# A four-layer attention and feed-forward kernel: rounded rows without a bound, a joint maximum for two score groups, and a new order of work

## What was changed

The rounded rows of layer d are turned as ScalarE leaves them; the piece that bounded them to 127 in magnitude on VectorE and its buffer go. The maxima of the first two score groups of layer a, which lie side by side in PSUM, are taken by one instruction. Banks are assigned anew, and so are the waits that belong to them. The constants are loaded in two parts. TensorE's dummy products are now products of a matrix of ones, half as many to a call, and three calls stand ahead of its first real work. The order of pieces in the prelude and in the loop is new on TensorE, ScalarE, GpSimd and VectorE; those of the loop on TensorE and VectorE are shown.

```diff
...
-        d_yc = sb("d_yc", [P, 2, P])
...
-        rows_a_at, proj_a_at, values_a_at = B0[:, 0:2 * P], M0[:, :], PT[:, 0:P]
-        scores_a_at = (SC[:, 0:512], SC[:, 512:1024], M0[:, :], M1[:, :])
-        weights_a_at, heads_a_at, back_a_at = (PT, B0, M0, B0), PT, B0
-        out_rows_a_at, out_a_at = PT[:, 0:P], M1[:, 0:P]
-        rows_b_at, sim_at, ffn_at = M0[:, 0:P], M1[:, :], M0[:, 0:P]
-        rows_c_at, queries_c_at, keys_c_at, values_c_at = M1[:, 0:P], M0[:, 0:P], B0[:, 0:P], M1[:, 0:P // 2]
-        weights_c_at, heads_c_at = (B0, M1), PT[:, 0:HEADS * VW]
-        out_rows_c_at, out_c_at = M1[:, 0:P], B0[:, 0:P]
-        rows_d_at, product_d_at = B0[:, 0:P], M1[:, 0:P]
...
+        rows_a_at, proj_a_at, values_a_at = M0[:, 0:2 * P], M0[:, :], B0[:, 0:P]
+        scores_a_at = (SC[:, 0:512], SC[:, 512:1024], M1[:, :], M0[:, :])
+        weights_a_at, heads_a_at, back_a_at = (PT, B0, M1, M0), PT, M1
+        out_rows_a_at, out_a_at = B0[:, 0:P], PT[:, 0:P]
+        rows_b_at, sim_at, ffn_at = M1[:, 0:P], M1[:, :], M1[:, 0:P]
+        rows_c_at, queries_c_at, keys_c_at, values_c_at = PT[:, 0:P], M1[:, 0:P], PT[:, 0:P], M0[:, 0:P // 2]
+        weights_c_at, heads_c_at = (B0, M0), B0[:, 0:HEADS * VW]
+        out_rows_c_at, out_c_at = PT[:, 0:P], B0[:, 0:P]
+        rows_d_at, product_d_at = M0[:, 0:P], PT[:, 0:P]
...
-            sp.dma_start(const[:, :], table).then_inc(S["first_loaded"], 16)
+            sp.dma_start(const[:, 0:C_COS], table[:, 0:C_COS]).then_inc(S["first_loaded"], 16)
             at(0, load_x)
             at(0, load_ctx)
+            sp.dma_start(const[:, C_COS:C_ALL], table[:, C_COS:C_ALL]).then_inc(S["table_loaded"], 16)
...
-            pe.wait_ge(S["setup_pool"], 4)
-            pe.wait_ge(S["first_loaded"], FIRST_LOADED)
+            pe.wait_ge(S["ones_ready"], 1)
 
 
             def first_turns():
+                pe.wait_ge(S["setup_pool"], 4)
+                pe.wait_ge(S["first_loaded"], FIRST_LOADED)
...
             def warm(n, by):
 
                 freed(pe, by)
-                for _ in range(n):
-                    pe.transpose(H[:, 512:512 + P], ident, ident)
+                for _ in range(n // 2):
+                    pe.matmul(H[:, 512:512 + P], ones[:, :], ones[:, :], start=True, stop=True)
...
-                pe.wait_ge(S["d_yc_ready"], t + 1)
-                freed(pe, by, ("xct_ready", 1, 1, t + 6), ("c_kbd_ready", 1, 1, t + 5), ("c_ptcopy", 2, 1, t + 2),
-                      ("a_o_ready", 1, 1, t + 5), ("a_ptcopy", GROUPS, 4, t + 5), ("x3_ready", 1, 1, t + 1),
+                pe.wait_ge(S["d_yr_ready"], t + 1)
...
-                pe.transpose(rows_d_at, d_yc[:, t % 2, :], ident).then_inc(S["d_ytr"], 1)
+                pe.transpose(rows_d_at, d_yr[:, t % 2, :], ident).then_inc(S["d_ytr"], 1)
...
+            warm(4, by=())
+            warm(4, by=())
+            warm(4, by=())
             first_turns()
-            rows_a(0, by=())
-            project_a(0, by=("first_ready", 1))
+            warm(4, by=())
+            warm(4, by=())
+            rows_a(0, by=("first_ready", 1))
...
 
             for s in range(5, STEPS):
+                at(s - 5, experts, 3)
+                at(s - 3, weights, 0)
+                at(s - 5, experts, 4)
+                at(s - 3, weights, 1)
+                at(s - 6, scores_c)
+                at(s - 3, weigh, 0)
+                at(s - 3, weights, 2)
+                at(s - 3, weigh, 1)
+                at(s - 3, weights, 3)
+                at(s - 3, weigh, 2)
                 at(s - 5, experts, 5)
                 at(s - 3, weigh, 3)
                 at(s - 5, experts, 6)
+                at(s - 5, experts, 7, (0,))
                 at(s - 3, heads_back_a)
+                at(s - 5, experts, 7, (1,))
                 at(s - 5, values_c)
-                at(s - 5, experts, 7, (0,))
                 at(s - 3, output_rows_a)
-                at(s - 5, experts, 7, (1,))
+                at(s - 5, feed_forward)
+                at(s - 3, output_a)
                 at(s - 6, weights_c, 0)
-                at(s - 3, output_a)
-                at(s - 5, feed_forward)
+                at(s - 8, product_d)
+                at(s - 6, weights_c, 1)
+                at(s - 4, hidden, 0)
+                at(s - 6, weigh_c, 0)
+                at(s - 3, rows_b)
+                at(s - 4, hidden, 1)
+                at(s - 3, similarities)
+                at(s - 2, rows_a)
+                at(s - 6, weigh_c, 1)
+                at(s - 5, rows_c)
+                at(s - 2, project_a)
+                at(s - 5, queries_c)
+                at(s - 6, output_rows_c)
+                at(s - 4, experts, 0, (0,))
+                at(s - 7, rows_d)
+                at(s - 2, values_a)
                 at(s - 3, keys_c)
-                at(s - 4, hidden, 0)
-                at(s - 6, weights_c, 1)
-                at(s - 6, weigh_c, 0)
-                at(s - 4, hidden, 1)
-                at(s - 3, rows_b)
-                at(s - 6, weigh_c, 1)
-                at(s - 2, rows_a)
-                at(s - 3, similarities)
-                at(s - 4, experts, 0, (0,))
-                at(s - 8, rows_d)
-                at(s - 2, project_a)
                 at(s - 4, experts, 0, (1,))
-                at(s - 5, rows_c)
-                at(s - 2, values_a)
-                at(s - 6, output_rows_c)
-                at(s - 5, queries_c)
-                at(s - 6, output_c)
                 at(s - 4, experts, 1)
                 at(s - 2, scores)
+                at(s - 6, output_c)
                 at(s - 4, experts, 2)
-                at(s - 4, experts, 3)
-                at(s - 2, weights, 0)
-                at(s - 4, experts, 4)
-                at(s - 2, weights, 1)
-                at(s - 2, weigh, 0)
-                at(s - 2, weights, 2)
-                at(s - 5, scores_c)
-                at(s - 8, product_d)
-                at(s - 2, weigh, 1)
-                at(s - 2, weights, 3)
-                at(s - 2, weigh, 2)
...
-                wait(act, S["d_yc_ready"], t - 1)
+
+                wait(act, S["d_ytr"], t - 1)
...
+            pool.memset(ones[:, :], 1.0).then_inc(S["ones_ready"], 1)
...
             def largest(t, g):
-                dve.wait_ge(S["a_score"], GROUPS * t + g + 1)
-                wait(dve, S["a_exp"], GROUPS * (t - 2) + g + 1)
-                dve.tensor_reduce(a_nmax[:, t % 2, GROUP * g:GROUP * (g + 1)],
-                                  scores_a_at[g].rearrange("p (h k) -> p h k", k=P),
-                                  AX_X, ALU.max, negate=True).then_inc(S["a_max"], 1)
+
+                n = 2 if g == 0 else 1
+                dve.wait_ge(S["a_score"], GROUPS * t + g + n)
+                wait(dve, S["a_exp"], GROUPS * (t - 2) + g + n)
+                of = SC[:, :] if g == 0 else scores_a_at[g]
+                dve.tensor_reduce(a_nmax[:, t % 2, GROUP * g:GROUP * (g + n)], of.rearrange("p (h k) -> p h k", k=P),
+                                  AX_X, ALU.max, negate=True).then_inc(S["a_max"], n)
 
             def sums_a(t):
...
-            def bounded_d(t):
-                dve.wait_ge(S["d_yr_ready"], t + 1)
-                wait(dve, S["d_ytr"], t - 1)
-                dve.tensor_scalar(d_yc[:, t % 2, :], d_yr[:, t % 2, :], ROUND + QMAX, ROUND - QMAX, ALU.min, ALU.max)\
-                    .then_inc(S["d_yc_ready"], 1)
...
 
             for s in range(5, STEPS):
-                at(s - 6, mean_d)
+                at(s - 4, expert_weights, 7)
+                at(s - 5, largest_c)
+                at(s - 4, weighted, 0)
+                at(s - 2, sums_a)
+                at(s - 6, amax_d)
+                at(s - 2, heads_a)
                 at(s - 4, weighted, 1)
                 at(s - 3, pairs_rest)
+                at(s - 4, add_x2)
                 at(s - 2, add_x1)
-                at(s - 4, add_x2)
+                at(s - 4, stats_c)
                 at(s - 2, stats_b)
-                at(s - 4, stats_c)
+                at(s - 4, mean_c)
                 at(s - 2, mean_b)
-                at(s - 4, mean_c)
                 if s - 2 < TILES + 4:
                     variances(s - 2)
                 at(s - 3, pairs_second)
                 if s - 2 < TILES + 2:
                     shifts(s - 2)
                 at(s - 3, threshold)
+                at(s - 6, scale_d)
                 at(s - 3, expert_weights, 0)
-                at(s - 7, bounded_d)
+                at(s - 6, inverse_d)
                 at(s - 3, expert_weights, 1)
-                at(s - 6, amax_d)
+                at(s - 6, factor_d)
+                at(s - 7, result)
+                at(s, stats_a)
+                at(s - 2, pair_sums_here, 5)
                 at(s - 5, sums_c)
-                at(s - 6, scale_d)
+                at(s, mean_a)
                 at(s - 5, heads_c)
-                at(s - 6, inverse_d)
-                at(s, stats_a)
-                at(s - 6, factor_d)
```

(251 more changed lines are left out.)

171 lines of the change are left out of this document (45 added, 126 removed).

## What the kernel has to compute

```python
x = x + attention(layernorm(x), ctx)        # a: 16 heads of 8, rotary positions, softmax over 128 keys
x = x + experts(layernorm(x))               # b: below
x = x + attention_strided(layernorm(x), ctx)# c: 16 heads of 8, keys at stride 1, 2, 4 or 8, biases
x = x + int8_product(layernorm(x), rhs)     # d: below

# b: 8 heads, 1,024 experts = 32 x 32 keys
sim = q . keys                              # two lists of 32 for each head
scores = s1[top 16][:, None] + s2[top 16]   # the 16 largest sums are kept
out = sum(gelu(x_norm . down) * relu(score) * up)   over the kept experts of each head

# d: rows and columns scaled to 127 by their largest magnitude
lhs_scale = maximum(max(abs(lhs), axis=2), 1e-12) / 127
q_lhs = clip(round(lhs / lhs_scale), -127, 127)
acc = q_lhs @ q_rhs                         # exact integers
out = acc * lhs_scale * rhs_scale
```

## Baseline

| | |
|---|---|
| time, median of 3 runs | 980.75 us (979.97 to 981.57) |
| profiled execution, its own time | 983.12 us |
| span of the profiled execution | 981.3 us |
| TensorE matmul busy | 903.9 us, 92% |
| VectorE busy | 906.9 us, 92% |
| ScalarE busy | 723.7 us, 74% |
| GpSimd busy | 737.8 us, 75% |

### Its profile

The page is one execution under the profiler, slowest core; times in us unless marked ns, Lnnn a source line. Parts: engine busy times, 40 slices in busy tenths (PEclk is TensorE's granted clock), DMA queues, the critical chain, the costliest instruction groups (busy, mean ns, idle before and its releaser), DMA issues.

```text
span 981.3 us, 24334 instructions
## 1 busy us (share of the span) xinstructions
PE 903.9 (92%) x7408; PEld 717.5 (73%) x7408; DVE 906.9 (92%) x3523; ACT 723.7 (74%) x2274; POOL 737.8 (75%) x471
## 2 busy tenths in 40 slices
PE   5878899999999999999999999999999999999886
PEld 4656777777777777777777777777777777777774
DVE  3598999999999999999999999999999999999982
ACT  3466777778787777887877778788777787877543
POOL 1277778877878887788888877878788778888930
PEclk9899999999999999999999999999999999999875
DMA  5000000000000000000000000000000000000000
GB/s 156 7 6 6 7 2 6 7 7 9 10 10 6 6 9 9 10 9 10 10 2 9 10 9 10 9 10 8 4 9 10 9 10 10 4 5 4 4 4 12
DMA packets 20400, 11.21 MB, mean 11 GB/s; under 512 B 3888, under 2 KB 20016, under 8 KB 20144
## 3 DMA queue, kind: packets, MB, share of 16 engines
q1 hardware_dynamic: 19024, 8.08, 3.1%
q10 hardware_dynamic: 1248, 1.57, 0.5%
HBM read 7.54 MB, written 2.10 MB: 10 GB/s over the span
## 4 chain that ended last, share of the span: by engine, by line
PE 42%; DVE 35%; issue 10%; ACT 10%; POOL 2%; DMA 1%; DVEq 0%; SPq 0%; POOLq 0%; ACTq 0%
PE H L463 11%; DVE b_w L1286 7%; DVE b_crest L1244 5%; DVE b_ctop L1250 4%; PE PT L412 4%; PE SC L520 4%; ACT L729 3%; DVE b_cg L1293 3%; PE M L444 3%; PE SC L387 3%; PE B L401 3%; DVE a_nmax L1181 3%; DVE b_ctop L1237 2%; POOL b_sum L998 2%; PE M L401 2%
## 5 line engine op out<-in xcount | busy, mean ns | idle before, releaser
L998 POOL TENSOR_TENSOR b_sum<-b_sim 128x1024 f32<-128x1024 f32 x224 | 551.2, 2482 | 96.8 <-DVE b_w L1286 96.6
L1286 DVE SCALAR_TENSOR_TENSOR b_w<-b_sum,b_thr 128x1024 f32<-128x1024 f32 x224 | 307.6, 1376 | 1.1
L463 PE MATMUL H<-const,b_w 128*128 128x128 f32 x2048 | 283.8, 281 | 8.2 <-DVE b_w L1286 7.5
L463 PEld LDWEIGHTS H<-const,b_w 128*128 128x128 f32 x2048 | 230.0, 143 | 71.2 <-DVE b_w L1286 36.8
L847 ACT ACTIVATE c_p<-SC,c_nmax 128x128 f32<-128x128 f32 (+3 forms) x512 | 109.9, 335 | 25.2 <-DVE c_nmax L1316 25.2
L760 ACT ACTIVATE a_p<-SC,a_nmax 128x128 f32<-128x128 f32 x256 | 69.8, 384 | 63.8 <-DVE a_nmax L1181 63.7
L982 POOL TENSOR_TENSOR rstd<-variance,neghalf 128x4 f32<-128x4 f32 (+3 forms) x37 | 34.4, 930 | 81.9 <-DVE variance L1162 81.7
L729 ACT ACT_TABLE_LOAD x64 | 82.1, 1283 | 1.1
L1026 POOL TENSOR_TENSOR b_cand<-b_rest,b_top 128x256 f32<-128x256 f32 x32 | 50.3, 1572 | 37.8 <-DVE b_rest L1223 37.8
L760 ACT ACTIVATE a_p<-M,a_nmax 128x128 f32<-128x128 f32 x256 | 74.4, 393 | 0.9 <-DVE a_nmax L1181 0.9
L722 ACT ACTIVATE a_pt<-B 128x512 f32<-128x512 f32 x64 | 39.0, 610 | 47.5 <-PE B L401 47.5
(11 more groups left out here) (170 smaller groups left out, 2070.3 us busy)
## 6 DMA issues: line engine op xcount, KB each, us to landing
a_x<-in_x_dram SPq DMA_DIRECT2D x32, 64.0 KB, 1.9
out_dram<-d_out SPq DMA_DIRECT2D x32, 64.0 KB, 1.8
a_ctx<-in_ctx_dram SPq DMA_DIRECT2D x64, 8.0 KB, 1.6
raw<-in_L_ffn_wq_dram ACTq DMA_DIRECT2D x1, 1024.0 KB, 6.3
a_ctx<-in_ctx_dram SPq DMA_DIRECT2D x32, 32.0 KB, 1.9
a_ctx<-in_ctx_dram SPq DMA_DIRECT2D x32, 16.0 KB, 1.6
raw<-n_L_ffn_expert_down_dram SPq DMA_DIRECT2D x1, 512.0 KB, 4.8
up_sb<-in_L_ffn_expert_up_dram SPq DMA_DIRECT2D x1, 512.0 KB, 5.0
```

Of the source, the lines that this page charges most:

```text
L463: last = pe.matmul(H[:, c * P:(c + 1) * P], b_w[:, h % NW, c * P:(c + 1) * P], ident, start=(h == 0 and c % 4 == 0), stop=(h == EH - 1), i ...
L998: pool.tensor_tensor(b_sum[:, (len(THERE) * t + k) % NS, :].rearrange("p (i j) -> p i j", j=NKEY), b_sim[:, t % 2, 2 * h, :].unsqueeze(2). ...
L1286: dve.scalar_tensor_tensor(b_w[:, h % NW, :], of, b_thr[:, t % 2, h:h + 1], of, ALU.is_ge, ALU.mult)\
```

## Measured

Slower: a run takes 13.3% more time than it did.

The changed kernel took 1,110.99 us (median of 4 runs, 1,109.03 to 1,113.16) against 980.36 us for the kernel before on the same chip: 1.1326 times as long, 95% interval 1.1301 to 1.1351. The forecast was 967 us.

What follows compares the result with a forecast made beforehand. VectorE was taken as the bound. From 980.75 us, 11.5 for cut work, 3 for idle time and 1.5 for dummy products were subtracted and 2 for the ends added: 966.75, forecast 967 us, range 957 to 976.

Steps and rivals of the forecast that it cites:

- a gain of 0.1 us per tile and 2 us of loss at the ends: New orders on every engine: close 0.1 us of VectorE's 0.75 us idle per tile, 3 us in all; lose about 2 us.
- The 11.5 us of work cut from VectorE: Bound on rounded rows (220 ns) and joined maxima (153 ns) leave VectorE: 0.37 us per tile, 11.5 us over 31 tiles.
- VectorE is the bound, what leaves its stream leaves the time: Steady part, VectorE 97.3% busy: work taken off it saves its time once per tile, if idle time stays where it is.
- The last 0.75 us of idle time per tile: VectorE in the steady part: of 28.33 us per tile it works some 27.6 and idles some 0.75.
- ScalarE has the slack for later exponentials: ScalarE's first exponentials start half a microsecond later after their scores, which its slack was claimed to absorb.
- The duration: VectorE's joint maximum of 1,024 columns: about 1,211 ns instead of 1,364 for two of 512 columns.
- The dummy products: Prelude on TensorE: dummy products starting first bring a fuller clock, counted as 1.5 us of a possible 2.0 and 1.1.
- The way to slower: TensorE closes a tile's loop; new banks and order add 0.57 us waiting against 0.37 saved: 987 us; slower's chance 0.08.

## Review

### Why the prediction was wrong

**Main cause: a store queued behind loads.** The prediction gave the new orders a gain of 0.1 us per tile and 2 us of loss at the ends. With them the kernel took 4.07 us more per tile, 126 us in 31. The new order calls VectorE's result of layer d earlier in the step than the old one did, when the store that frees its buffer has not yet been issued, since SyncE, whose order did not change in the loop, issues it only behind context loads that wait for the rows of a later tile. VectorE stood idle 86.7 us before results, up to 4.8 us a tile, and GpSimd, ScalarE and TensorE behind it. With three result buffers in place of two the kernel took 1,021.05 us instead of 1,110.99; with two buffers and the store ahead of the loads it took 1,021.15. That is 90 of the 131 us. In it is what TensorE lost while its granted clock was down to 0.50 after each stall, for some 4 us in the tile looked at. Neither the step at which a buffer is wanted nor SyncE's order had been looked at, because in the trace before nobody waited for a store.

**Second cause: VectorE and GpSimd started on memory together.** The prediction gave no price to two engines meeting at the memory. In the new orders GpSimd began the 1,024 pair sums of head 0 at about the moment (0.33 us ahead in the tile looked at) at which VectorE began the expert weights of head 5, one of eight heads. These took 2,571 ns on average instead of 1,298, and 3,010 ns in the median once the store's wait was gone. With three result buffers, and those sums moved behind one shorter piece of GpSimd's, they took 1,726 ns in the median, and the kernel 979.81 us instead of 1,021.05. In the profiled executions of these two kernels the weights of head 5 took 90.1 and 54.2 us in all, those of the other heads 296.8 and 302.8 us; VectorE's whole busy time fell by 29.9 us and the span by 37.8 us. So some four fifths of the gain are time in which VectorE had been held. The rest is idle time: with three buffers alone VectorE had waited 9.3 us for TensorE's turned expert weights between 300 and 800 us, and not at all with the sums moved.

The two steps, taken one after the other, make up the whole loss, 90 + 41 = 131 us; the second was not tried without the first. What then was left of the change, cuts, banks and orders together, took the time of the kernel before (ratio 0.9986, 0.9968 to 1.0004). The 11.5 us of work cut from VectorE did not show as a gain: its busy time was 909.3 us against 906.9, as its expert weights still took 357.0 us in all against 349.1, and some other instructions were longer too.

**"VectorE is the bound, what leaves its stream leaves the time": wrong for the kernel before.** It was 97.3% busy, yet 0.22 us less of its work per tile, forecast as 6.8 us in 31 tiles, moved the time from 982.35 to 981.19 us, ratio 0.9995 with 1 inside its interval, and a tile took 28.33 us with and without it. The last 0.75 us of idle time per tile are a sign that another chain closes the tile. By the trace it ran through TensorE's turning of the expert weights, 14.5% of the chain between 300 and 700 us, against 4.8% for VectorE's making of them; no run shortened that turning.

**"ScalarE has the slack for later exponentials": wrong in the old order.** The duration was forecast well (1,211 ns; 1,223 measured), but one joint maximum hands over its first value when both groups are done. Alone in the kernel before it saved VectorE 0.15 us per tile and took 1,002.51 us against 982.35. ScalarE waited 2.7 us instead of 2.0 us a tile for maxima, its exponentials became 10.0% of the chain, and VectorE waited 0.9 us instead of 0.4 us a tile for the heads at the end of it: 28.90 instead of 28.33 us a tile. In the new order, with both causes above taken out, ScalarE waited for maxima only 9.3 us in 18 tiles, and no harm of the joint maximum can be seen; it was not taken out of that kernel alone.

**The dummy products: 1.5 us not seen.** The prediction counted 1.5 us for a fuller clock in the prelude, from the dummy products that now start first. In the changed kernel's trace TensorE's granted clock was 1.00 between 20 and 40 us, where it had been 0.80 and 0.86, but the first threshold came at 54.0 us instead of 54.4, and between 40 and 60 us the clock was 0.90 instead of 1.00. Three more traces with the same prelude had 0.91, 0.79 and 0.83 between 20 and 40 us and the first threshold at 53.6, 56.2 and 58.7 us. Neither a fuller clock nor a gain can be told from this spread, and the dummy products were not run alone.

**The way to slower** had been named in the prediction as TensorE, held by new banks and order, at 987 us. The new banks did tie TensorE's `rows_c` to the late result, but what was late was a transfer, and the size was off by 124 us.

### What to carry to other kernels

When a piece moves in an engine's order, check each wait in it against the moment its releaser now comes, waits that were silent in the old trace too: for a store look at when the issuing queue gets to it, and keep it ahead of loads that wait for something else, or give it one buffer more. A busy share does not say whether an engine is the bound. At 97.3%, with a wait in every tile, 0.22 us less work for VectorE bought nothing; at 97.9% (three result buffers, 200 to 900 us) some 1.1 us less per tile came back in full, and that time had been recorded as busy although VectorE was held. Joining two instructions delays the first reader of the first half, so look at who reads first; and when an instruction has doubled in time on the same shape, look at what GpSimd started with it.

### What the runs showed of the hardware

VectorE's instruction on two SBUF operands (expert weights, 128 x 1,024, 1.28 us when undisturbed) and GpSimd's sums did not share the memory but took turns. In the kernel with three result buffers GpSimd's 1,024 sums took 1.91 us and VectorE's weights beside them 3.00 us; elsewhere in the same tile the weights kept their 1.28 us, and the sums beside them took 3.02 us. Where a shorter piece of GpSimd's (0.62 us) stood beside the weights of head 5, these took 1.72 us. In each pair one of the two had its undisturbed time, and the other had the time of both, to 0.2 us. The profile counts the time of being held as busy.

This agrees with the Trainium skill, SBUF — State Buffer, section SBUF: two separate sides: the shared pair of ports is an exclusive lock, held for the whole instruction by whichever started first, a VectorE operation with two SBUF inputs or a GpSimd operation that reads SBUF. Which of the two started first the trace shows only where the starts lie apart: in the changed kernel the sums began 0.33 us ahead and took 1.91 us, and the weights took 2.66 us. In the two pairs of the kernel with three buffers VectorE's record begins 0.02 us ahead both times, and VectorE was held in one and GpSimd in the other.
